# Four-level mixer on one core: level-1 attention with 32-row score pieces, a later context read, and two pieces of work moved

## The chip, the core and the metric

The kernel is one program on one core of a Trainium2 chip. The metric is the device time of one execution in microseconds (us); lower is better. In the text PE is the matrix engine (TensorE), PEld its weight loads, DVE the vector engine, ACT the scalar engine, POOL GpSimd and SP the engine whose queue issues most of the DMAs. PSUM is the memory that PE writes, in banks of 512 fp32 columns.

## What is computed

A residual stream `x` of 2048 tokens by 128 passes through four levels; each adds an attention and a feed-forward part. The parts that the change touches, cut from the reference:

```python
x = x + _L0_xattn_ref(_layernorm(x), ctx_768, ...)     # level-0 attention
x = x + _L0_ffn_ref(_layernorm(x), ...)                # ternary weights, int8 tokens, depthwise conv
x = x + _L1_xattn_ref(_layernorm(x), ctx_768, ...)
...
def _L1_xattn_ref(...):                # 32 sequences of 64 tokens, 4 heads of 32
    scores = jnp.einsum('bthd,bghd->bhtg', Q, K) / np.sqrt(DH)
    topv, topi = jax.lax.top_k(scores, 32)
    probs = jax.nn.softmax(topv, axis=-1)
    attn = jnp.zeros_like(scores).at[bi, hi, ti, topi].set(probs)
    attn_mean = attn.mean(axis=1)      # mean over the heads
    c_t = jnp.einsum('btg,bgd->btd', attn_mean, V)
    scale_in, shift_in = jnp.split(c_t @ W_film_in + b_film_in, 2, axis=-1)
    ...
    y = s4d(x, log_dt, A_re, A_im, ...)  # a convolution with a kernel made of exp(dt*A*l)
    ...
    xt = xt + h                          # a feed-forward part
    return layernorm(xt, g_norm_out, b_norm_out)
```

## The kernel before

The program is a row of stages, one after the other; each has a block per engine, and a stage starts when all engines have left the one before. Tokens lie in 16 tiles of 128 (`NT`), a tile holding two sequences of 64; some stages go by chunks of 4 tiles (`TC`, 4 chunks, `NC`). Within a stage each engine's order is the order in which the code issues, and semaphores join the engines. Nothing reorders it.

**Level-0 attention** (`stage_l0_xattn`, L372) runs a pipeline over the 16 tiles. DVE takes the maximum of a tile's scores (`maximum`, L536 and L538), shifts them (L544), divides the output (L549, L553) and adds it to `x` (L558). POOL makes `kspread`, the keys spread by head (L673), two tiles ahead, and adds a bias (L679). PE's scores of a tile wait for that tile's `kspread`.

**Level-0 feed-forward** (`stage_l0_ffn`, L821) runs by chunks. Its start on DVE: `S4dKernel.start_on_vector` (L729 to L741), the sums of absolute weights (L946, L947), the quantising of both weight matrices (L952 to L954, twice), the reciprocal standard deviation of the tokens and the product mean times rstd (L366, L305), then `quantized(0)` (L965 to L970). ACT normalises the first chunk (L315) when L305 is done, and raises it to integers (L1045) when L967 is done. `S4dKernel` (L694) computes the convolution kernel of level 1 on POOL in the same stage (L749, L752 and on), from a `dt` by ACT (L719) and two sines by ACT (L721, L722).

**Level-1 attention** (`stage_l1_attention`, L1100) runs over 16 tiles. For a tile, in order of need:
- PE: keys (L1157), the normalised tokens transposed (L1161), queries (L1165); ACT copies `kT`, `xnT`, `qT` out of PSUM (L1290, L1292, L1296).
- POOL: `kspread` (L1344), the keys of a sequence once per head with the other heads' rows zero.
- PE: scores (L1171), one matmul per sequence, 256 columns (4 heads by 64 keys).
- DVE: scores plus mask (L1246), four rounds of the eight largest and their removal (L1253, L1260), then `film_context` (L1238) of the tile before, then the kept exponentials, their sum and its inverse (L1268, L1269, L1271).
- POOL: probabilities (L1351); PE: values (L1178), the heads' mean by four accumulating matmuls against the identity (`p_at`, L1184); ACT copies it (`AT`, L1304); PE: context (`p_c`, L1191); DVE reads it in `film_context` (L1238); PE: FiLM matmul (L1445); ACT copies (L1452); POOL modulates (L1457 to L1462).

The wait of `film_context(t - 1)` stands in DVE's tile `t`, between the last removal and the exponentials:

```python
                    last.then_inc(taken_ready, 1)
                    if has(t, -1):
                        film_context(t - 1)
                    dve.wait_ge(exp_done, t + 1)
```

**The closing norm** (scratch `l1o`, L1664) comes after the level-1 feed-forward (`stage_l1_ffn`, L1573). It broadcasts gain and bias by PE (L1681, L1682) and then works by chunks: DVE normalises (L288), POOL adds the bias to `x` (L1693) and multiplies by the gain (L1696), DVE adds both (L1715) and `TileStore` takes the next norm's mean and variance (L341 to L349).

## Time and profile before

| | |
|---|---|
| median of 3 runs | 1196.51 us (1196.5 to 1196.58) |
| profiled execution | 1195.89 us |
| its span in the trace | 1194.2 us |
| mean granted PE clock (1 is 2.4 GHz) | 0.743 |
| PE, DVE, ACT, POOL busy | 785.8, 755.2, 405.2, 397.9 us |
| level-0 attention | 11.1 to 112.4 us |
| level-0 feed-forward | 112.4 to 222.1 us |
| level-1 attention | 222.1 to 396.2 us |
| level-1 convolution, feed-forward | 396.2 to 501.2 us |
| closing norm | 501.2 to 524.9 us |
| level-1 experts, levels 2 and 3 | 524.9 to 1194.2 us |

Stages follow one another, so the time is the sum of the stages, and each stage is read by itself. A busy PE is not a PE at its peak; its instructions take longer at the lower clock. A matmul in fp32 shows as two records.

### The profile page before, as it was taken

The page shows a single profiled execution, that of the slowest core. Times are in us where ns is not written, and L with a number is a line of the kernel's source. Part 1 is how long each engine was busy: PE and PEld are TensorE (multiplying, and loading weights), DVE is VectorE, ACT ScalarE, POOL GpSimd, SP SyncE. Part 2 cuts the span into 40 slices and gives each one's busy share as a digit, 9 for nine tenths or more (in the row PEclk, how much of TensorE's full clock was granted, in tenths as well). Part 3 has the DMA queues.
Part 4 walks back from the last instruction along what each step waited for, and adds up shares of the span by engine and source line. Part 5 has one row for each costly group of instructions (what it writes and reads, how often), then busy time and mean ns, then how long its engine had stood idle before and what let it go on. Part 6 is the DMA issues. An engine that isn't in the chain of part 4 may idle for free. (4 is left out here: it accounts for less than half of the span.)

```text
span 1194.2 us, 21152 instructions
## 1 busy us (share of the span) xinstructions
PE 785.8 (66%) x7623; PEld 576.9 (48%) x7633; DVE 755.2 (63%) x2348; ACT 405.2 (34%) x755; POOL 397.9 (33%) x517
## 2 busy tenths in 40 slices
PE   4884587467776868634489916545899999932232
PEld 2653343345554765432279804423578778720111
DVE  4997486686777144555558765675536556558985
ACT  3896531322222203212123222133344444422221
POOL 3444899143344210024624400000012122113553
PEclk9998798555555658855589955766979999975555
DMA  8400000011000005001164320000000000000000
GB/s 294 167 2 2 0 1 1 16 54 56 20 1 1 2 1 88 1 0 52 47 200 159 129 77 1 1 1 0 1 2 2 2 3 2 2 1 0 10 9 18
DMA packets 23418, 42.53 MB, mean 36 GB/s; under 512 B 2658, under 2 KB 13507, under 8 KB 22580
## 3 DMA queue, kind: packets, MB, share of 16 engines
q1 hardware_dynamic: 21044, 36.50, 9.4%
q0 software_dynamic: 2272, 4.69, 1.2%
q8 instruction: 62, 1.02, 0.3%
q14 instruction: 40, 0.33, 0.1%
HBM read 22.56 MB, written 8.40 MB: 26 GB/s over the span
## 5 line engine op out<-in xcount | busy, mean ns | idle before, releaser
L3002 POOL TENSOR_TENSOR l3x_probs<-l3x_E,l3x_inv 128x1024 f32<-128x1024 f32 x16 | 30.9, 1934 | 103.2 <-DVE l3x_inv L3041 103.2
L362 ACT ACT_TABLE_LOAD x9 | 11.5, 1283 | 144.2 <-PEq L151 144.2
L3027 DVE TENSOR_REDUCE l3x_top<-l3x_p_s 128x8 f32<-128x512 f32 x32 | 20.6, 686 | 59.5 <-PE l3x_p_s L2873 59.5
L2016 POOL DMA_INDIRECT moe_replies<-l1gb_inbox x39 | 38.6, 990 | 57.4 <-DVE l1gb_inbox L2151 52.9
L2105 ACT ACTIVATE l1gb_hidden<-l1gb_hidden 128x512 f32<-128x512 f32 x39 | 24.6, 630 | 72.1 <-DVE l1gb_hidden L2137 67.6
L2062 PE MATMUL l1gb_p_h<-l1gb_xT,l1gb_w_now 128*128 128x128 f32 x312 | 44.6, 288 | 6.3 <-issue 4.7
L673 POOL TENSOR_TENSOR l0x_kspread<-l0x_kT,l0x_groupmask 128x512 f32<-128x512 f32 x32 | 32.7, 1044 | 47.5 <-ACT l0x_kT L600 47.5
L917 PE MATMUL l0f_p_h<-l0f_hpad,l0f_taps 128*128 128x512 f32 x96 | 47.0, 639 | 0.0
L3364 PE MATMUL l3fb_p_h<-identity_bf,l3fb_hq 128*128 128x128 bf16 x64 | 8.3, 311 | 55.6 <-DVE l3fb_hq L3302 55.6
L2062 PEld LDWEIGHTS l1gb_p_h<-l1gb_xT,l1gb_w_now 128*128 128x128 f32 x312 | 39.5, 198 | 10.4 <-issue 8.9
L1171 PE MATMUL l1a_p_scores<-l1a_kspread,l1a_qT 128*64 128x256 f32 x64 | 17.5, 638 | 38.5 <-POOL l1a_kspread L1344 38.1
L2071 PE MATMUL l1gb_p_y<-params_l1w,l1gb_hidden 128*128 x312 | 41.1, 275 | 0.7 <-ACT l1gb_hidden L2105 0.7
L3008 POOL TENSOR_TENSOR l3x_xb<-x,out_bias_l_bo 128x128 f32<-128x128 f32 x16 | 7.3, 457 | 96.8 <-DVE x L3058 96.8
L1457 POOL TENSOR_TENSOR l_text<-l_text,l_film_spread 128x256 f32<-128x256 f32 x16 | 11.6, 724 | 82.9 <-ACT l_text L1452 82.9
L2137 DVE TENSOR_TENSOR l1gb_hidden<-l1gb_p_h,params_l1g 128x512 f32<-128x512 f32 x39 | 26.8, 688 | 19.2 <-issue 12.0
L2071 PEld LDWEIGHTS l1gb_p_y<-params_l1w,l1gb_hidden 128*128 128x128 f32 x312 | 37.9, 192 | 0.9 <-issue 0.9
L1260 DVE MATCH_REPLACE8 l1a_left<-l1a_best,l1a_left 128x64 f32<-128x64 f32 x192 | 37.9, 209 | 0.0
L2012 POOL DMA_INDIRECT moe_slots<-l1g_rows,l1g_slot_of x32 | 33.6, 1049 | 10.0 <-issue 10.0
L2853 PE MATMUL l3x_p_qk<-ctxT,params_l3x 96*128 96x128 f32 x256 | 33.9, 289 | 3.4 <-PEq L151 3.4
L3364 PEld LDWEIGHTS l3fb_p_h<-identity_bf,l3fb_hq 128*128 128x128 bf16 x64 | 6.2, 141 | 61.5 <-DVE l3fb_hq L3302 61.5
L3295 POOL TENSOR_TENSOR l3fb_h_a<-l3fb_h_a,l3fb_h_big 128x512 f32<-128x512 f32 x16 | 25.8, 1633 | 28.0 <-DVE l3fb_h_big L3289 28.0
L2862 PE MATMUL l3x_p_qk<-l3x_xnT,params_l3x 128*128 128x128 f32 x256 | 34.5, 291 | 0.6 <-ACT l3x_xnT L2946 0.6
(658 smaller groups left out, 2533.6 us busy)
## 6 DMA issues: line engine op xcount, KB each, us to landing
l1gb_w_now<-params_l1w SPq DMA_DIRECT2D x39, 256.0 KB, 2.3
params_l1w<-in_l1w SPq DMA_DIRECT2D x2, 2048.0 KB, 12.0
l_toeplitz<-s4d_lags SPq DMA_DIRECT2D x64, 64.0 KB
moe_slots<-l1f_blank SPq DMA_DIRECT2D x1, 2535.0 KB, 16.1
l1gb_inbox<-moe_slots SPq DMA_DIRECT2D x9, 260.0 KB, 5.1
params_l3x<-in_l3x SPq DMA_DIRECT2D x1, 2048.0 KB, 22.6
l1g_rows<-moe_replies SPq DMA_DIRECT2D x8, 256.0 KB, 5.1
params_l2x<-in_l2x SPq DMA_DIRECT2D x1, 1028.5 KB, 16.0
```

The costliest lines, as they stand in the source:

```text
L673: pool.tensor_tensor(kspread[:, b, :, :], wide(kT[:, b * S:(b + 1) * S].unsqueeze(1), [P, HG, S]), wide(groupmask[:].unsqueeze(2), [P, HG, ...
L917: last = pe.matmul(p_h[:, k, :].rearrange("p (b n) -> p b n", n=S), taps[:, 3 * k + side, :], hpad[:, k, :, side:side + S], start=(side == ...
L1260: last = dve.match_replace(left[:, h, :], best[:, r, h, :], src[:, h, :], TAKEN)
L2012: pool.indirect_dma_start(moe.slots[:, :], bass.IndirectOffsetOnAxis(slot_of[:, k, t:t + 1], 0), rows[:, t, k, :], None).then_inc(scattere ...
L2016: pool.indirect_dma_start(moe.replies[:, :], bass.IndirectOffsetOnAxis(inbox[:, j, D:D + 1].bitcast(I32), 0), outbox[:, j, :], None).then_ ...
L2062: last = pe.matmul(p_h[j % 2][:, k * P:(k + 1) * P], w1_now[j % AHEAD][:, k * P:(k + 1) * P], xT[j % 2][:], start=True, stop=True)
L2071: last = pe.matmul(p_y[j % 2][:, 0:D], g[j % 2][:, k * P:(k + 1) * P], w2[:, bass.ds(e * F + k * P, P)], start=(k == 0), stop=(k == K - 1))
L2137: dve.tensor_tensor(blocks(h[j % 2]), blocks(p_h[j % 2]), wide(w("b1")[:, bass.ds(e * K, K)].unsqueeze(2), [P, K, P]), ALU.add).then_inc(h ...
L2853: last = pe.matmul(p_qk[:, j, :], w("Wk", DC)[:, j * P:(j + 1) * P], core.ctxT[0:DC, t * P:(t + 1) * P], start=True, stop=True)
L2862: last = pe.matmul(p_qk[:, j, :], w("Wq")[:, j * P:(j + 1) * P], xnT[:], start=True, stop=True)
L3002: pool.tensor_tensor(Pn[:], E[:], wide(inv[:].rearrange("p a j -> p j a").unsqueeze(3), [P, J, 2, S]), ALU.mult)\
L3295: pool.tensor_tensor(self.a[:, at], self.a[:, at], self.big[:, at], ALU.add).then_inc(self.added, 1)
```

## The change

**Level-1 attention.** `kspread` and `ctile` go. A tile's scores become eight matmuls, one per sequence and head, of 32 rows, 64 columns in, 64 out; each head writes a PSUM bank of its own. The values become one matmul for both sequences. The mean over heads becomes eight 64-by-64 matmuls, two per head, whose results ACT copies into the two diagonal blocks of a 128-by-128 `AT` that POOL zeroes once; the context is then one matmul with `AT`. PE does the FiLM matmul of tile t-3 ahead of values and mean of tile t-1, and DVE reads the context of tile t-2 after the second round of tile t. The FiLM matmul has one PSUM bank instead of two.

**State kernel.** `S4dKernel` splits into methods. Its first part moves into level-0 attention: DVE's inverse after tile 2, its angles after tile 14, POOL's 14 operations of `decay_on_gpsimd` after the bias of tile 2 and a pair of halving operations after each of the tiles 4 to 9, ACT's exponential after tile 0, and its sines after the last tile.

**Start of level-0 feed-forward.** rstd and mean go ahead of the weights; the second matrix is quantised behind `quantized(0)`; PE waits for each matrix only where it uses it.

**Closing norm.** Gain and bias are broadcast at the start of the level-1 feed-forward; POOL adds the bias to `x` there, and DVE subtracts the mean and multiplies by the gain behind each chunk's store. The closing stage keeps one multiply-add per tile, then the statistics of all 16 tiles.

```diff
@@ level-0 attention, DVE and POOL
                     if t:
                         moments(t - 1)
+                    if t == 2:
+                        s4d.inverse_on_vector(dve)
+                    if t == NT - 2:
+                        s4d.angle_on_vector(dve)
...
                     with_bias(t)
+                    if t == 2:
+                        s4d.decay_on_gpsimd(pool)
+                    if 4 <= t < 4 + s4d.HALVINGS:
+                        s4d.halving_on_gpsimd(pool, 1)
@@ level-0 feed-forward, DVE
-                for n, (name, out) in enumerate((("w1T", wq1[:]), ("w2T", wq2[:].rearrange("p k n -> p (k n)")))):
+                def quantized_weights(n, name, out):
...
-                on_dve_rstd(dve)
-                norm.on_vector(dve)
...
+                quantized_weights(0, "w1T", wq1[:])
                 quantized(0)
+                quantized_weights(1, "w2T", wq2[:].rearrange("p k n -> p (k n)"))
@@ level-1 attention, PE
                     for b in range(2):
-                        last = pe.matmul(p_scores[b * S:(b + 1) * S, :, :], qT[:, b * S:(b + 1) * S], kspread[:, b, :, :],
-                                         start=True, stop=True)
+                        of = slice(b * S, (b + 1) * S)
+                        for h in range(H):
+                            rows = slice(h * DH, (h + 1) * DH)
+                            last = pe.matmul(p_scores[of, h, :], qT[rows, of], kT[rows, of], start=True, stop=True)
...
                     for h in range(H):
-                        last = pe.matmul(p_at[:], probs[:, h, :], core.ident[:], start=(h == 0), stop=(h == H - 1))
+                        for b in range(2):
+                            of = slice(b * S, (b + 1) * S)
+                            last = pe.matmul(p_at[of, :], probs[of, h, :], core.ident[of, of], start=(h == 0), stop=(h == H - 1),
+                                             skip_group_check=True)
...
-                    for b in range(2):
-                        last = pe.matmul(p_c[:, b * S:(b + 1) * S], v[:, b, :], AT[:, b * S:(b + 1) * S], start=True, stop=True)
-                    last.then_inc(c_done, 1)
+                    pe.matmul(p_c[:], v[:], AT[:], start=True, stop=True).then_inc(c_done, 1)
@@ level-1 attention, DVE
+                        if r == 1 and has(t, -2):
+                            film_context(t - 2)
                     last.then_inc(taken_ready, 1)
-                    if has(t, -1):
-                        film_context(t - 1)
@@ level-1 feed-forward: POOL, DVE
+                for c in range(NC):
+                    at = slice(c * TC, (c + 1) * TC)
+                    pool.tensor_tensor(core.x[:, at, :], core.x[:, at, :], wide(bias[:].unsqueeze(1), [P, TC, D]), ALU.add)\
+                        .then_inc(offset_added, 1)
...
+                    for t in range(c * TC, (c + 1) * TC):
+                        dve.scalar_tensor_tensor(text.data[:, t, :], text.data[:, t, :], text.mv[:, t, 0:1], gain[:],
+                                                 ALU.subtract, ALU.mult).then_inc(centered, 1)
@@ closing norm, DVE
+                for t in range(NT):
+                    dve.scalar_tensor_tensor(core.x[:, t, :], text.data[:, t, :], text.rstd[:, t:t + 1], core.x[:, t, :],
+                                             ALU.mult, ALU.add).then_inc(stored, 1)
```

How instructions now stand on the engines, at two places. PE's order in a steady tile of level-1 attention, before (names: `p_front` holds transposed tokens and queries, `p_at` the mean over heads, `p_c` the context):

```order
L1157 MATMUL l1a_p_k<-ctxT,params_l1x 128x128
L1161 MATMUL l1a_p_front<-identity,l1a_xn 128x128
L1178 MATMUL l1a_p_v<-params_l1x,l1a_ctile 64x128 x2
L1165 MATMUL l1a_p_front<-l1a_xnT,params_l1x 128x128
L1171 MATMUL l1a_p_scores<-l1a_kspread,l1a_qT 64x256 x2
L1184 MATMUL l1a_p_at<-identity,l1a_probs 64x128 x4
L1191 MATMUL l1a_p_c<-l1a_AT,l1a_v 128x64 x2
L1445 MATMUL l1a_p_film<-l_film_weights,l_film_ctxT 128x256
```

The same tile now:

```order
L1198 MATMUL l1a_p_front<-ctxT,params_l1x 128x128
L1200 MATMUL l1a_p_front<-identity,l1a_xn 128x128
L1205 MATMUL l1a_p_front<-l1a_xnT,params_l1x 128x128
L1213 MATMUL l1a_p_scores<-l1a_kT,l1a_qT 64x64 x8
L1476 MATMUL l1a_p_film<-l_film_weights,l_film_ctxT 128x256
L1220 MATMUL l1a_p_weigh<-params_l1x,ctxT 128x128
L1227 MATMUL l1a_p_weigh<-identity,l1a_probs 64x64 x8
L1234 MATMUL l1a_p_c<-l1a_AT,l1a_v 128x128
```

The values went behind the scores and next to the mean, FiLM went ahead of both, and fourteen matmuls became twenty-one, sixteen of them 64 by 64.

DVE's order at the start of the level-0 feed-forward, behind the two sums of weights, before:

```order
L949 TENSOR_SCALAR l0f_wmean<-l0f_p_y 128x2
L950 RECIPROCAL l0f_winv<-l0f_wmean 128x2
L952 TENSOR_SCALAR l0f_raised<-params_l0f,l0f_winv 128x512
L953 TENSOR_SCALAR l0f_raised<-l0f_raised 128x512
L954 TENSOR_SCALAR l0f_wq<-l0f_raised 128x512
L952 TENSOR_SCALAR l0f_raised<-params_l0f,l0f_winv 128x512
L953 TENSOR_SCALAR l0f_raised<-l0f_raised 128x512
L954 TENSOR_SCALAR l0f_wq<-l0f_raised 128x512
L366 RECIPROCAL x_rstd<-l0f_x_token_std 128x16
L305 SCALAR_TENSOR_TENSOR l0f_x_minus_mean_rstd<-x_mean_var,x_rstd 128x16
L958 TENSOR_SCALAR l0f_wstep<-l0f_wmean 128x2
L965 TENSOR_REDUCE l0f_peak<-l0f_x_xn 128x4
```

and now:

```order
L366 RECIPROCAL x_rstd<-l0f_x_token_std 128x16
L305 SCALAR_TENSOR_TENSOR l0f_x_minus_mean_rstd<-x_mean_var,x_rstd 128x16
L993 TENSOR_SCALAR l0f_wmean<-l0f_p_y 128x2
L994 TENSOR_SCALAR l0f_wstep<-l0f_wmean 128x2
L995 RECIPROCAL l0f_winv<-l0f_wmean 128x2
L998 TENSOR_SCALAR l0f_g<-params_l0f,l0f_winv 128x512
L999 TENSOR_SCALAR l0f_g<-l0f_g 128x512
L1000 TENSOR_SCALAR l0f_wq<-l0f_g 128x512
L1007 TENSOR_REDUCE l0f_peak<-l0f_x_xn 128x4
```

The row that ACT waits for to normalise (L305) stands ahead of the quantising, and one matrix is quantised ahead of the first chunk instead of two.

## Rows read from the trace of the kernel before

**Rows 1.** Windows of stages: level-1 attention (columns in the first line)

```profile
core 0: us, PE busy (x) PEld busy (x) DVE busy (x) ACT busy (x) POOL busy (x), PEclk, DMA share, GB/s
...
222.10:396.20 174.10, 118.67 (x437) 84.68 (x437) 122.11 (x862) 50.27 (x151) 71.84 (x135) 0.54 0.06 25
```

**Rows 2.** All instructions of line 1246, the score read, first on DVE

```profile
L1246 DVE TENSOR_TENSOR l1a_score<-l1a_p_scores,l1a_unseen x16: 408/410/425, 229.5 to 377.5; 128x256 f32<-128x256 f32 x16
```

**Rows 3.** Line 1238, `film_context`: what ended DVE's idle time (us, times)

```profile
  PE l1a_p_c L1191: 36.9, 15
```

**Rows 4.** Timeline of PE, one steady tile (start us, us, engine, line, operation)

```profile
300.64 1.12 PE L1171 MATMUL l1a_p_scores<-l1a_kspread,l1a_qT 128*64 128x256 f32 x4 [2.54 <-POOL l1a_kspread L1344]
301.51 1.91 PE L1184 MATMUL l1a_p_at<-identity,l1a_probs 128*64 128x128 f32 x8
303.82 1.08 PE L1191 MATMUL l1a_p_c<-l1a_AT,l1a_v 64*128 64x64 f32 x4 [0.40 <-issue]
304.84 1.22 PE L1445 MATMUL l1a_p_film<-l_film_weights,l_film_ctxT 128*128 128x256 f32 x2
...
306.63 1.12 PE L1178 MATMUL l1a_p_v<-params_l1x,l1a_ctile 96*64 96x128 f32 x4
307.67 0.80 PE L1165 MATMUL l1a_p_front<-l1a_xnT,params_l1x 128*128 128x128 f32 x2
```

**Rows 5.** Timeline of DVE, last tile of level-1 attention

```profile
385.08 0.18 DVE L1271 RECIPROCAL l1a_inv<-l1a_total 128x4 f32<-128x4 f32 x1
```

**Rows 6.** Timeline of the end of level-1 attention

```profile
394.84 0.45 POOL L1462 TENSOR_TENSOR l_mod<-l_mod,l_text 128x128 f32<-128x128 f32 x1
```

**Rows 7.** Timeline of ACT, the tile of rows 4

```profile
308.51 0.27 ACT L1296 COPY l1a_qT<-l1a_p_front 128x128 f32<-128x128 f32 x1 [0.36 <-PE l1a_p_front L1165]
```

**Rows 8.** Timeline of POOL in level-0 attention, one tile

```profile
42.89 2.04 POOL L673 TENSOR_TENSOR l0x_kspread<-l0x_kT,l0x_groupmask 128x512 f32<-128x512 f32 x2 [2.96 <-ACT l0x_kT L600]
```

**Rows 9.** Timeline of DVE in the same tile

```profile
42.90 1.07 DVE L538 SCALAR_TENSOR_TENSOR l0x_topc<-l0x_top,l0x_least 128x16 f32<-128x16 f32 x1
...
47.06 1.22 DVE L536 TENSOR_REDUCE l0x_top<-l0x_p_scores 128x16 f32<-128x1024 f32 x1
```

**Rows 10.** Timeline of POOL at the start of level-0 feed-forward

```profile
114.36 2.76 POOL L1091 TENSOR_TENSOR l0f_taps<-identity,params_l0f 128x1536 f32<-128x1536 f32 x1
117.09 0.47 POOL L749 TENSOR_SCALAR l0f_s4d_re<-params_l1s,l0f_s4d_dt 128x64 f32<-128x64 f32 x1
...
123.48 0.43 POOL L749 TENSOR_SCALAR l0f_s4d_t<-l0f_s4d_em 128x64 f32<-128x64 f32 x1
```

**Rows 11.** Timeline of DVE there

```profile
120.71 0.51 DVE L952 TENSOR_SCALAR l0f_raised<-params_l0f,l0f_winv 128x512 f32<-128x512 f32 x1
...
126.16 0.69 DVE L965 TENSOR_REDUCE l0f_peak<-l0f_x_xn 128x4 f32<-128x512 f32 x1 [1.74 <-ACT l0f_x_xn L315]
```

**Rows 12.** Timeline of ACT there

```profile
112.48 1.28 ACT L362 ACT_TABLE_LOAD   x1 [4.99 <-PEq L151]
...
127.37 1.65 ACT L1045 ACTIVATE l0f_raised<-l0f_x_xn,l0f_to_int,l0f_up 128x128 f32<-128x128 f32 x4 [1.34 <-DVE l0f_up L967]
```

**Rows 13.** Timeline of the closing norm

```profile
501.23 1.28 ACT L362 ACT_TABLE_LOAD   x1 [9.53 <-PEq L151]
...
523.85 0.17 DVE L349 TENSOR_SCALAR x_mean_var<-l1o_x_new_mv 128x8 f32<-128x8 f32 x1
```

**Rows 14.** Timeline of DVE in level-0 feed-forward, multiply-adds

```profile
189.81 1.12 DVE L985 SCALAR_TENSOR_TENSOR x<-l0f_p_y,l0f_deq,x 128x128 f32<-128x128 f32 x4
```

**Rows 15.** Timeline of DVE, statistics of 16 tiles in the convolution stage

```profile
439.42 3.19 DVE L1564 BATCH_NORM_STATS2 l1m_stats<-l_text 128x6 f32<-128x128 f32 x16
442.64 1.17 DVE L1568 BATCH_NORM_AGGREGATE l_text_mean_var<-l1m_stats 128x2 f32<-128x6 f32 x16
```

**Rows 16.** Timeline of PE in level-3 attention, 64-by-64 matmuls

```profile
905.12 1.16 PE L2873 MATMUL l3x_p_s<-l3x_kT,l3x_qT 64*64 64x64 f32 x64
...
911.46 1.16 PE L2904 MATMUL l3x_p_o<-l3x_PT,l3x_v 64*64 64x64 f32 x64
```

More of the change, by code:

```diff
@@ L762, in on_gpsimd, with halving_on_gpsimd, ts, tt @@
         tt(v["em1"], v["em1"], v["t1"], ALU.mult)
-        for _ in range(self.HALVINGS):
+        self.pool_done = st.n
+    def halving_on_gpsimd(self, pool, times):
+        v = self.v
+        st = Steps(pool, self.pool_steps, self.pool_done)
+        def ts(out, a, s1, s2, op0, op1=ALU.bypass):
+            st.done(pool.tensor_scalar(out, a, s1, s2, op0, op1))
+        def tt(out, x, y, op):
+            st.done(pool.tensor_tensor(out, x, y, op))
+        for _ in range(times):
             ts(v["t1"], v["em1"], 2.0, None, ALU.add)
             tt(v["em1"], v["em1"], v["t1"], ALU.mult)
+        self.pool_done += st.n
+    def on_gpsimd(self, pool):
+        v, w, NS = self.v, self.w, self.NS
+        qre, qim, pa, pb, kernel = self.qre, self.qim, self.pa, self.pb, self.core.kernel
+        st = Steps(pool, self.pool_steps, self.pool_done)
+        def ts(out, a, s1, s2, op0, op1=ALU.bypass):
+            st.done(pool.tensor_scalar(out, a, s1, s2, op0, op1))
+        def tt(out, x, y, op):
+            st.done(pool.tensor_tensor(out, x, y, op))
         pool.wait_ge(self.sines_ready, 2)
@@ L907, in second @@
                         pe.wait_ge(x_done, c * TC)
+                    else:
+                        pe.wait_ge(wq_ready, 2)
                     for i in range(TC):
@@ L1273, in _ @@
                 tiles(dve, body)
+                film_context(NT - 2)
                 film_context(NT - 1)
@@ L1296, in queries, with weighing @@
                     act.copy(qT[:], p_front[:, 2, :]).then_inc(qT_ready, 1)
-                def values(t):
-                    act.wait_ge(v_done, t + 1)
-                    act.copy(v[:], p_v[:]).then_inc(v_ready, 1)
-                def mean_probs(t):
+                def weighing(t):
                     act.wait_ge(A_turned, t + 1)
-                    act.copy(AT[:], p_at[:]).then_inc(AT_ready, 1)
+                    if t == 0:
+                        act.wait_ge(AT_blank, 1)
+                    for b in range(2):
+                        of = slice(b * S, (b + 1) * S)
+                        last = act.copy(AT[of, of], p_at[of, :])
+                    last.then_inc(AT_ready, 1)
+                    act.copy(v[:], p_v).then_inc(v_ready, 1)
                 def body(t):
@@ L1580, in stage_l1_ffn @@
         norm = Normed(core, s, TC, text)
+        gain, bias = s.sb("gain", [P, D]), s.sb("bias", [P, D])
         hT = s.sb("hT", [P, CH])
@@ L1633, in body @@
                     level2.on_tensor(pe, c + 1)
+                pe.matmul(p_y[:, 0, :], core.ones_row[:], core.row("l1_g_out"), start=True, stop=True)
+                pe.matmul(p_y[:, 1, :], core.ones_row[:], core.row("l1_b_out"), start=True, stop=True).then_inc(rows_done, 1)
                 turn(0)
@@ L1642, in _ @@
                 on_act_rstd(act)
+                act.wait_ge(rows_done, 1)
+                act.copy(gain[:], p_y[:, 0, :]).then_inc(rows_ready, 1)
+                act.copy(bias[:], p_y[:, 1, :]).then_inc(rows_ready, 1)
                 for c in range(NC):
@@ L1686, in _ @@
                 on_act_rstd(act)
-            @block.gpsimd
-            def _(pool):
-                def chunk(c):
-                    if has(c, -1, NC):
-                        pool.wait_ge(stored, (c - 1) * STORE_STEPS + 1)
-                    pool.tensor_tensor(xb[:], core.x[:, bass.ts(c, TC), :], wide(bias[:].unsqueeze(1), [P, TC, D]), ALU.add)\
-                        .then_inc(xb_ready, 1)
-                    pool.wait_ge(xn_ready, c + 1)
-                    pool.tensor_tensor(scaled[:], norm.xn[:], wide(gain[:].unsqueeze(1), [P, TC, D]), ALU.mult).then_inc(scaled_ready, 1)
-                pool.wait_ge(rows_ready, 2)
-                chunk(0)
-                with pool.Fori(1, NC) as c:
-                    chunk(c)
             @block.vector
```

217 lines of the change are left out of this document (102 added, 115 removed).

## The prediction

> **What bounds the kernel now.** I read four views: the windows of the stages, the idle time in front of single lines, the timelines of the places that the change touches, and the order of the instructions. Stages follow one another, so each edit is priced in its own stage and the prices are added. The sum is made against the profiled execution, 1195.89 us; the median of the runs is 1196.51, 0.6 more. A measurement of this kernel can tell about 0.2% (2.4 us) from no change.
>
> Level-1 attention is the longest of the stages touched: 174.1 us, PE at a mean clock of 0.54, DVE busy for only 122.1 [rows 1]. DVE reads scores 16 times, first at 229.5 and last at 377.5 [rows 2]: (377.48 - 229.54) / 15 = 9.86 us a tile. In 15 of them DVE stops in front of `film_context` for the context, 36.9 us in all, 2.46 a tile [rows 3]. In the same tile PE itself stands idle for 2.54 us, until POOL's `kspread` [rows 4]. So neither engine sets the pace; a ring does: POOL spreads the keys, PE scores, PE takes the mean behind the scores, ACT copies, PE makes the context, DVE reads it at the end of its tile. From 377.48 to 385.16, a last tile without the wait [rows 2, 5], DVE needs 7.68, and 7.78 with 0.1 until the next read. That is the floor that DVE sets.
>
> **Level-1 attention, part by part.** Removing `kspread` takes POOL out of the ring. The late read of the context (tile t-2 in the middle of tile t) gives the context more than a tile to arrive. What may still bound is PE's own ring, since its tile t begins when the context of the tile before is done. I build it from [rows 4]. The period there is 10.38; less the wait for `kspread`, 2.54, it is 7.84. Then:
> - Scores: four records of 256 columns took 0.87 (300.64 to 301.51). Now there are 16 records of 64 columns. Bounds: one at a time, by L1184 (eight records of 128 columns in 1.91 plus its gap, so 0.213 to 0.24 for one, half of it for 64 columns) 16 times 0.107 and 0.2 to end, 1.9 us; side by side, by L2873, where 64 records of 64 by 64 took 1.16 [rows 16], 0.018 each, doubled to 0.036 since the clock's levels 1.2 and 2.4 GHz lie a factor of two apart and rows 1 stand near the lower, 0.6. The pieces take different rows of PE, as in L2873, so I take 0.7: -0.17.
> - Mean: from 1.91 to 16 records of 64 columns, of which only two kinds of pieces can lie side by side: half of 16 times 0.107 and 0.5 around it, 1.35: -0.56. Bounds 0.7 and 1.9.
> - Context: one matmul instead of two, 1.02 to 0.51 (303.82 to 304.84): -0.51. Values likewise, 1.04 to 0.52, but they no longer fill the time in which ACT copies `kT` and `xnT` before the queries, some 0.65 with copies like [rows 7]: together +0.2.
> - The mean is copied in two pieces, with the values' copy behind it, where one copy left a gap of 0.40: +0.4. The copy of `qT` stands open in front of the scores: 0.27 and its start [rows 7], +0.35.
>
> Sum 7.84 - 0.17 - 0.56 - 0.51 + 0.2 + 0.4 + 0.35 = 7.55, just under DVE's 7.78. So DVE becomes the bound: 15 times (9.86 - 7.80) = -30.9. Behind the last tile the stage now takes from 377.48 to 395.29 [rows 6], 17.8; one context matmul, one values matmul and the shorter mean take about 1.9 off. **Term -32.8.** The ends are -35 (a shorter tail) and, with every piece one at a time, a ring of 7.55 + 1.2 + 0.55 = 9.3, which leaves 15 times (9.86 - 9.3) + 1.9 = -10.
>
> **State kernel in level-0 attention.** The 14 operations of the decay took 117.09 to 123.48, 6.4 us [rows 10]. POOL is idle for 2.96 in front of a pair of `kspread` [rows 8], so the pair behind the decay is 6.4 - 2.96 = 3.4 late. The pair of rows 8 ends at 44.93, and the maximum that needs its scores starts at 47.06 [rows 9]; about 1 us of that is slack. DVE stands busy without a gap there, so the rest, **+2.4**, is a shift of the whole pipeline. DVE's inverse (five operations) falls into that wait. The halvings go two per tile, about 0.9 with their gaps by the row at 123.48, into 2.96 of idle: nothing, and 0.9 for a tile where the cover is gone. The angles and the sines fall at the end, where DVE and ACT wait for the last tiles. Bounds 0 (slack of 3.4) and +6.4 (none).
>
> One thing POOL does to DVE shows here: the small L538 takes 1.07 beside the first half of `kspread`, which runs from 42.89 for half of 2.04 [rows 8, 9]. A DVE operation of that kind ends when POOL's does. A decay operation is 0.25 to 0.5 long, so this costs less than what `kspread` costs already: nothing more.
>
> **Start of level-0 feed-forward.** ACT begins to raise the first chunk at 127.37, 14.89 after the stage's first table load at 112.48 [rows 12]. Now: the load 1.28 and its square root 0.3, the reciprocal, then L305, which I expect held until POOL's taps end (117.12) as in the case above, so 4.85 after the start; three small operations, 0.65; one matrix, 1.5 (120.71 to 122.22 in [rows 11]); then `quantized(0)`, whose first operation starts 1.21 before the raise (126.16 to 127.37). 4.85 + 0.65 + 1.5 + 1.2 = 8.2, against 14.89: **-6.7**. The second matrix, 1.5, is quantised while ACT raises the chunk for 1.65 [rows 12] and PE turns it; if that cover fails, +1.5. If L305 is not held, -9.4.
>
> **Closing norm.** It takes from 501.23 to 524.02, 22.8 us [rows 13]. Now: load, square root, reciprocal 1.9; 16 multiply-adds at 0.26 (four in 1.12, overlapping [rows 14]) 4.2; statistics 3.2 and 1.2 [rows 15]; 10.5 in all: -12.3. The level-1 feed-forward gets two row matmuls and their copies in front (+0.85), and four multiply-adds of 1.1 per chunk on DVE, whose next normalisation waits behind them; PE is the busy engine there, so I take half, +2.3. POOL's four bias additions lie beside PE's work. **Term -9.1**; bounds -12 and -6.
>
> **Sum:** +2.4 - 6.7 - 32.8 - 9.1 = -46.2, so 1195.89 - 46.2 = 1149.7, and 0.6 more for a median: **1150**. The clock's grants fall differently over the later stages in a shifted program; I allow 4 us either way.
>
> **The rivals.**
> 1. *The small pieces take turns.* Ring 9.3 as above, DVE waits for scores instead of contexts, level-1 attention gains about 10 to 12 instead of 32.8: 1172. For it: PE in this stage runs at a clock near 0.5, its records are in one order, and 7.55 lies only 0.23 below DVE's floor. Against it: 64 by 64 pieces at 0.018 each [rows 16]. Part of it (0.5 us a tile) gives 1155. Chance 0.2.
> 2. *Pieces that write the same PSUM bank take turns.* The mean's two kinds of pieces write one bank, the scores' four go to four banks. Then the mean takes 1.9, the ring 8.1, and the stage 15 times 0.3 = 4.5 longer: 1154.5. Against it: L2904 in level 3, where pieces of different rows of PE write one bank, takes the same 1.16 for 64 as L2873, whose pieces write different ones [rows 16]. Chance 0.08. The Trainium skill, TensorEngine Tiling (Array Packing), "Restrictions and Gotchas", says that different row tiles cannot access the same PSUM bank at the same time; by that rule this rival, not the forecast, would hold, and the trace does not agree with it as a matter of time.
> 3. *Slower: every small matmul pays for its own weights.* A weight load of 64 columns would then stand open in front of each piece, some 0.2 (L1178's four records take 1.04 [rows 4]), so 32 records at 0.107 + 0.2 = 0.31 take 9.9 where 2.05 was counted, and the ring becomes 15.4: 15 times (15.4 - 7.8) = +114, 1264. It decides for slower from a ring of 7.8 + 46.2 / 15 = 10.9, that is from 0.17 for each record. Against it: L1184, with a load for each record pair, already gets 0.213 to 0.24 for 128 columns, and rows 16 get 0.018. Chance 0.03.
> 4. *Another wait replaces the context's.* ACT now copies in one order `kT`, `xnT`, `qT`, two normalised tiles, exponentials, FiLM, mean, values; if DVE waits at the end of its tile for exponentials that stand behind such a copy, half of the gain of this stage goes: 1166. For it: ACT's row of waits grew. Against it: its copies are 0.27 each and it is busy for 50.3 of 174 [rows 1]. Chance 0.1.
>
> **How the numbers follow.** The forecast (DVE bounds level-1 attention) has 0.58, the rivals 0.2, 0.08, 0.03, 0.1; 0.01 is left for an accident that cancels all. The forecast's own range is 1143 to 1156, from the bounds of the terms (-3 for an L305 that is not held, -2 for the tail, +4 for level 0, +3 for the norm, and the clock). The range of 8 in 10 has to take in rival 2, rival 4 and most of rival 1's cases, whose price is 1155 to 1172: 1142 to 1169. Faster by over 0.2% is every case but rival 3 and the accident: 0.96; within 0.2%: 0.01; slower: 0.03.
>
> **What would show it.** In the profile of the changed kernel: DVE's score reads 7.8 apart and no idle time in front of `film_context` or the scores (rival 1: DVE idle until scores; rival 4: until the exponentials). Eight score matmuls within about 0.7 and the mean within 1.35 (rivals 1 to 3: 1.9 and more). In level-0 attention, one `topc` of DVE about 2.4 late behind the decay and the stage that much longer. The raise of the first chunk about 8.2 after its stage's start. The closing stage 10.5 long. The forecast is wrong if level-1 attention does not shrink by 28 to 36, or if the other three parts together give less than 9 or more than 18.

## The result and the profile after

The changed kernel takes 1154.95 us (median of 4 runs, 1152.55 to 1156.11), the kernel before on the same chip 1196.55: ratio 0.9647, 95% interval [0.9629, 0.9664]. 1150 was forecast, 1142 to 1169 as the range. The profiled execution took 1154.63 us with a span of 1152.9, 41.3 less than the 1194.2 of before.

The windows of the stages, with the stages' own starts as bounds:

```profile
core 0: us, PE busy (x) PEld busy (x) DVE busy (x) ACT busy (x) POOL busy (x), PEclk, DMA share, GB/s
...
9.76:117.83 108.07, 82.05 (x1264) 56.95 (x1264) 80.07 (x141) 80.95 (x167) 49.46 (x81) 0.94 0.29 109
117.83:220.32 102.49, 68.99 (x271) 36.85 (x274) 66.77 (x121) 33.30 (x64) 79.30 (x112) 0.83 0.00 0
220.32:362.74 142.42, 89.57 (x693) 64.75 (x694) 122.08 (x862) 50.70 (x167) 50.74 (x88) 0.50 0.08 31
362.74:411.51 48.77, 41.90 (x544) 38.03 (x544) 15.12 (x49) 6.26 (x16) 5.08 (x4) 0.60 0.01 2
411.51:470.56 59.05, 46.72 (x224) 31.80 (x224) 35.11 (x128) 17.31 (x25) 10.50 (x9) 0.88 0.27 45
470.56:481.84 11.28, 0.00 (x0) 0.00 (x0) 8.71 (x49) 1.59 (x2) 0.00 (x0) 0.50 0.00 0
481.84:1152.90 671.06, 429.86 (x4883) 329.67 (x4890) 420.08 (x963) 214.62 (x332) 175.08 (x161) 0.76 0.10 32
```

| term | forecast | before, us | after, us | measured |
|---|---|---|---|---|
| level-0 attention | +2.4 | 101.33 | 108.07 | +6.7 |
| level-0 feed-forward | -6.7 | 109.70 | 102.49 | -7.2 |
| level-1 attention | -32.8 | 174.10 | 142.42 | -31.7 |
| level-1 feed-forward and closing norm | -9.1 | 80.20 | 70.33 | -9.9 |
| start, convolution, all behind | 0 (4 either way) | 728.87 | 729.59 | +0.7 |
| sum | -46.2 | 1194.2 | 1152.9 | -41.3 |

The row of level-1 attention answers to [rows 1]: DVE is busy for the same 122 us, the stage is 31.7 shorter, and PE now runs at 0.50, the lower of its levels, throughout. All its score reads, and the context reads:

```profile
L1287 DVE TENSOR_TENSOR l1a_score<-l1a_p_scores,l1a_unseen x16: 408/408/425, 227.4 to 345.6; 128x256 f32<-128x256 f32 x16
its engine sat idle before it (us, times) until:
  PE l1a_p_scores L1213: 2.6, 1
```

```profile
L1279 DVE SCALAR_TENSOR_TENSOR l_film_ctxT<-l1a_p_c,text_mask x16: 260/291/292, 246.4 to 357.8; 128x128 f32<-128x128 f32 x16
its engine sat idle before it (us, times) until:
  PE l1a_p_c L1234: 4.1, 1
```

The period is (345.6 - 227.4) / 15 = 7.88 where it was 9.86 [rows 2]. The 36.9 us in front of the context [rows 3] have become one wait of 4.1 behind the last tile. The exponentials wait for no engine: their group (16 of them, 6.8 us busy, 426 ns each) has 1.7 us idle in front of it, 0.1 a tile, without a releaser:

```profile
L1309 DVE SCALAR_TENSOR_TENSOR l1a_E<-l1a_left,l1a_E 128x256 f32<-128x256 f32 x16 | 6.8, 426 | 1.7
```

DVE bounds the tiles, as forecast. PE in one steady tile, which answers to [rows 4] (the tile now holds twenty-two matmuls; the twenty-one of the order above is a miscount):

```profile
298.63 0.52 PE L1213 MATMUL l1a_p_scores<-l1a_kT,l1a_qT 32*64 32x64 f32 x16 [1.06 <-DVE l1a_score L1287]
299.08 1.22 PE L1476 MATMUL l1a_p_film<-l_film_weights,l_film_ctxT 128*128 128x256 f32 x2
300.10 0.63 PE L1220 MATMUL l1a_p_weigh<-params_l1x,ctxT 96*128 96x128 f32 x2
300.66 1.12 PE L1227 MATMUL l1a_p_weigh<-identity,l1a_probs 64*64 64x64 f32 x16
302.69 0.76 PE L1234 MATMUL l1a_p_c<-l1a_AT,l1a_v 128*128 128x128 f32 x2 [0.91 <-ACT l1a_v L1349]
```

The eight score matmuls take 0.45 to the start of FiLM (0.7 was forecast, 1.9 if they took turns), the mean 1.12 (1.35; 1.9), and PE now waits for DVE to have read the scores. That wait of 1.06 holds an estimated 0.4 that the copy of `qT` costs anyway, so PE's ring is, by estimate, about 7.2 us: 0.7 below DVE's tile, where the forecast had 7.55. Rivals 1 to 3 are out by these rows, rival 4 by the exponentials above.

### The profile page after: what moved, and what is told of

Read it like the earlier page. It is cut to its first block and busy times, and to the rows that moved or that the text cites. A ratio compares the mean times of both kernels' runs of the same rounds, so it can differ in the third digit from the quotient of the medians.

```text
span 1152.9 us, 21605 instructions
## 1 busy us (share of the span) xinstructions
PE 759.1 (66%) x7879; PEld 558.0 (48%) x7889; DVE 754.1 (65%) x2346; ACT 404.7 (35%) x772; POOL 371.6 (32%) x466
## 5 line engine op out<-in xcount | busy, mean ns | idle before, releaser
L3025 POOL TENSOR_TENSOR l3x_probs<-l3x_E,l3x_inv 128x1024 f32<-128x1024 f32 x16 | 30.9, 1932 | 103.3 <-DVE l3x_inv L3064 103.3
L362 ACT ACT_TABLE_LOAD x9 | 11.5, 1283 | 142.8 <-PEq L151 142.8
L2085 PEld LDWEIGHTS l1gb_p_h<-l1gb_xT,l1gb_w_now 128*128 128x128 f32 x312 | 39.5, 198 | 11.8 <-issue 10.1
L2876 PEld LDWEIGHTS l3x_p_qk<-ctxT,params_l3x 96*128 96x128 f32 x256 | 32.6, 206 | 3.6 <-issue 3.6
L2905 PE MATMUL l3x_p_o<-params_l3x,ctxT 96*64 96x512 f32 x128 | 32.5, 630 | 1.3 <-DVE l3x_oT L3076 1.3
## 6 DMA issues: line engine op xcount, KB each, us to landing
params_l3x<-in_l3x SPq DMA_DIRECT2D x1, 2048.0 KB, 22.3
```

Of the source, the lines that this page charges most:

```text
L2085: last = pe.matmul(p_h[j % 2][:, k * P:(k + 1) * P], w1_now[j % AHEAD][:, k * P:(k + 1) * P], xT[j % 2][:], start=True, stop=True)
L2876: last = pe.matmul(p_qk[:, j, :], w("Wk", DC)[:, j * P:(j + 1) * P], core.ctxT[0:DC, t * P:(t + 1) * P], start=True, stop=True)
L2905: last = pe.matmul(p_o[a * S:(a + 1) * S, b, :, :], core.ctxT[0:DC, t * P + b * S:t * P + (b + 1) * S], wv[:, a, :], start=True, stop=True)
L3025: pool.tensor_tensor(Pn[:], E[:], wide(inv[:].rearrange("p a j -> p j a").unsqueeze(3), [P, J, 2, S]), ALU.mult)\
```

## What the miss in level-0 attention is

The forecast had the stage 2.4 longer; it is 6.7 longer. POOL's last decay operation and the delayed `kspread`:

```profile
44.38 0.32 POOL L770 TENSOR_TENSOR s4d_em<-s4d_em,s4d_t 128x64 f32<-128x64 f32 x1
44.78 2.04 POOL L680 TENSOR_TENSOR l0x_kspread<-l0x_kT,l0x_groupmask 128x512 f32<-128x512 f32 x2
```

PE, which waits for it, and the granted clock in stretches of 3 us (columns as above):

```profile
46.97 1.98 PE L462 MATMUL l0x_p_scores<-l0x_kspread,l0x_qT 64*64 64x512 f32 x8 [2.05 <-POOL l0x_kspread L680]
...
50.11 1.91 PE L481 MATMUL l0x_p_probsT<-identity,l0x_E 128*128 128x128 f32 x8
```

```profile
42.00:45.00 3.00, 2.09 (x58) 1.52 (x58) 2.90 (x6) 2.34 (x5) 2.41 (x8) 1.00 0.07 22
45.00:48.00 3.00, 1.03 (x8) 0.33 (x8) 1.05 (x3) 1.85 (x4) 2.23 (x3) 0.75 0.00 0
48.00:51.00 3.00, 3.00 (x18) 2.12 (x11) 1.92 (x3) 0.52 (x2) 0.63 (x1) 0.50 0.00 0
51.00:54.00 3.00, 2.27 (x23) 1.92 (x25) 1.19 (x3) 1.94 (x5) 2.48 (x5) 0.50 0.02 5
54.00:57.00 3.00, 3.00 (x56) 1.68 (x48) 1.34 (x3) 2.28 (x4) 0.00 (x0) 0.54 0.00 0
```

The lateness was forecast: PE stands idle for 2.05. What was not: PE ran at 2.4 GHz until then, and behind the idle time it is granted 1.2 GHz for some 10 us, with its matmuls at nearly twice their length. PE is then late for two more tiles. DVE's small operation `topc` (L538) comes once a tile. Its first and last start in the next line lie three tiles and 22.3 us apart, where three undisturbed tiles take 15.8:

```profile
L538 DVE SCALAR_TENSOR_TENSOR l0x_topc<-l0x_top,l0x_least x4: 174/490/1020, 36.3 to 58.6; 128x16 f32<-128x16 f32 x4
```

Experiments 3, 5, 6, 7, 9 and 11 contain the same level-0 attention, so there are seven profiles of it. In each, PE stands idle there (1.6 to 2.35 us) and falls to 1.2 GHz. The stretch lasts 3.4 us in experiments 7 and 11, 6.8 in 5 and 6, and 10.2 in 3, 9 and the first profile; the three tiles lose 4.2, 4.7 to 4.9, and 6.2 to 6.5. The stage as a whole takes 105.6 to 109.6 in these seven. The first four experiments put this and level-1 attention to the test.

**1. The decay in five pieces.**

```diff
-                    if t == 2:
-                        s4d.decay_on_gpsimd(pool)
-                    if 4 <= t < 4 + s4d.HALVINGS:
+                    if 2 <= t < 7:
+                        s4d.decay_on_gpsimd(pool, t - 2)
+                    if 7 <= t < 7 + s4d.HALVINGS:
```

> Edit: the 14 operations of the decay on POOL go three per tile behind the bias of tiles 2 to 6 instead of 14 at once behind tile 2, the halvings behind tiles 7 to 12. Level-0 attention took 108.05 us with the change and 101.33 before. Theory A (the decay in one piece holds a pair of kspread back, PE stands idle for 2.05 and then runs at the lower clock for some 8 us): three operations, about 1.3 us, fit into the 2.96 us that POOL is idle in a tile, PE never waits, the granted clock stays at 1.0, and level-0 attention falls to 101 to 102, the whole kernel by 5.5 to 6.5. Rival B (the pipeline has no slack for any work on POOL or DVE there; what is added is paid wherever it stands): the stage stays within 1 us of 108. Rival C (only DVE's five inverse operations, 1.4 us, are paid for in any case): it falls to about 103.

Measured: 1153.22 us, ratio to before 0.9626 [0.961, 0.9642]; the stage took 106.00. In the tiles concerned it went as theory A has it: the clock stays at 1.00 from 42 to 60 us, and they lose 1.1, about DVE's inverse. The stage met none of the three forecasts. One early tile took 1.6 longer, which also happens in runs where nothing differs up to there (experiments 3 and 9), and the end of the stage fell to the lower clock. 106.00 lies within the 105.6 to 109.6 of the unedited stage, and with the feed-forward behind it the two stages take 211.1, where the six profiles with both stages unedited have 209.5 to 212.1. The whole can't be told from the changed kernel either. The tiles gained, and no gain shows in the stages or in the whole.

**2. PE kept busy through the wait.**

```diff
                     values(t)
+                    if t == 4:
+                        pe.wait_ge(qT_ready, t + 2)
+                        for _ in range(9):
+                            pe.matmul(p_in[:, 3, :], core.ident[:], core.ident[:], start=True, stop=True)
                     if t + 1 < NT:
                         scores(t + 1)
```

> Edit: nine matmuls of 128 by 128 into an unused part of PSUM are put on PE in front of the scores that wait for the late kspread, so that PE works through most of the wait; nothing of the delay itself is changed. Theory A (about half of the loss of 6.7 us is the lateness, the other half the lower clock that follows PE's idle time): the granted clock stays near 1.0 from 47 to 55 us, the matmuls behind the wait take half of what they took (the eight records of scores 1.0 instead of 2.0, the transposes of the probabilities 1.0 instead of 1.9), and the stage falls from 108.05 to between 104.0 and 105.5. Rival B (the loss is lateness alone, the clock only shows it): the clock changes and the stage stays within 0.7 of 108.

Measured: 1152.15 us, ratio 0.9617 [0.96, 0.9634]; the stage took 105.92. PE with the filling (L521), and its clock:

```profile
45.48 2.27 PE L521 MATMUL l0x_p_in<-identity 128*128 128x128 f32 x18
47.68 1.09 PE L462 MATMUL l0x_p_scores<-l0x_kspread,l0x_qT 64*64 64x512 f32 x8
...
49.36 1.04 PE L481 MATMUL l0x_p_probsT<-identity,l0x_E 128*128 128x128 f32 x8
```

```profile
45.00:48.00 3.00, 2.90 (x29) 2.46 (x28) 1.65 (x5) 2.49 (x4) 2.78 (x4) 1.00 0.00 0
48.00:51.00 3.00, 2.62 (x23) 1.73 (x15) 2.09 (x3) 1.09 (x4) 1.22 (x2) 1.00 0.02 5
51.00:54.00 3.00, 2.44 (x65) 1.47 (x65) 2.85 (x6) 2.97 (x6) 1.90 (x4) 1.00 0.00 0
```

```profile
L542 DVE SCALAR_TENSOR_TENSOR l0x_topc<-l0x_top,l0x_least x4: 176/854/1019, 36.9 to 55.4; 128x16 f32<-128x16 f32 x4
```

The delay is the same, PE stays at 1.00, the scores take 1.09 instead of 1.98 and the transposes 1.04 instead of 1.91. From one `topc` to the next the tiles here take 6.55, 6.61 and 5.28, where the changed kernel has 6.56, 7.41 and 8.34, and an undisturbed tile 5.28: 2.6 lost instead of 6.5. So the forecast's +2.4 is the price of the lateness, and the other 3.9 is the clock (1.6 to 3.9 over the seven profiles). Theory A holds for the tiles. The stage missed its range, since its end fell to the lower clock here too: 105.92 lies within the spread of the unedited stage, and the two stages together took 211.1 here as well, so no gain shows there.

## Where level-1 attention's gain comes from

**3. The context read early again.**

```diff
-                        if r == 1 and has(t, -2):
-                            film_context(t - 2)
                     last.then_inc(taken_ready, 1)
+                    if has(t, -1):
+                        film_context(t - 1)
```

> Edit: the changed kernel with DVE's context read put back to where it stood before (tile t-1, behind the last removal in tile t); the small pieces stay. It tells how much of level-1 attention's gain of 31.6 us comes from the late read. Theory A (the small pieces and the end of kspread alone shorten the chain so that the context comes nearly in time): DVE idles 0 to 0.8 us a tile in front of the read, level-1 attention grows by 0 to 12 us over 142.5. Rival B (the late read is what gives the gain): DVE idles 1.5 to 2.5 a tile there, the stage grows by 22 to 32.

Measured: 1152.24 us, ratio 0.9618 [0.9602, 0.9634]; level-1 attention 139.28. Neither theory had this sign: without the late read the stage is 3.1 us **shorter**. DVE at the end of a tile, in the experiment:

```profile
304.89 0.28 DVE L1279 SCALAR_TENSOR_TENSOR l_film_ctxT<-l1a_p_c,text_mask 128x128 f32<-128x128 f32 x1
305.09 0.41 DVE L1309 SCALAR_TENSOR_TENSOR l1a_E<-l1a_left,l1a_E 128x256 f32<-128x256 f32 x1
```

The context is there in time, and its read stands where DVE would wait for its own last removal: the period is 7.73, and a steady tile takes 7.70. In the middle of the rounds the read covers no such wait: the period is 7.88, and in the changed kernel itself the first two tiles, which read no context, take 7.73 and 7.70 and all later ones 7.90. That is 15 times 0.15 = 2.3; the rest lies behind the last tile, where two contexts were still to be read.

**4. Only the late read, in the kernel before.** The edit is that of the diff, in the old kernel.

> Edit: the kernel before with one thing of the change alone: DVE reads the context of tile t-2 after the second round of tile t; kspread and all matmuls stay as they were. Theory A (kspread, PE and the context are one ring, which POOL and PE set at about 9.9 us a tile wherever DVE reads it): the wait moves from the read to another place, the period stays at 9 to 9.9, level-1 attention falls by 0 to 12 from 174.1. Rival B (the late read breaks the ring by itself): the period falls to 7.9 to 8.3 and the stage by 22 to 30.

Measured: 1197.38 us, ratio 0.9994 [0.998, 1.0009]; level-1 attention 175.13, period 9.63: theory A, though the stage did not fall at all. What ended the idle time in front of DVE's exponentials (L1268), of its score read (L1246), and of PE's scores (L1171):

```profile
  ACT l1a_E L1317: 16.7, 12
```

```profile
  PE l1a_p_scores L1171: 14.1, 12
```

```profile
  POOL l1a_kspread L1345: 41.4, 15
```

Of the 36.9 in front of the context 8.6 are left, behind the last tile; 16.7 now stand in front of the exponentials and 14.1 in front of the score read. PE still waits 2.8 a tile for `kspread`.

**7. The matmuls of before behind the scores, late read kept.**

```diff
-                    pe.matmul(p_v, core.ctxT[0:DC, bass.ts(t, P)], w("Wv", DC), start=True, stop=True)
+                    for b in range(2):
+                        pe.matmul(p_v[:, b, :], core.ctxT[0:DC, t * P + b * S:t * P + (b + 1) * S], w("Wv", DC), start=True, stop=True)
...
+                        last = pe.matmul(p_at, probs[:, h, :], core.ident[:], start=(h == 0), stop=(h == H - 1))
...
-                    pe.matmul(p_c[:], v[:], AT[:], start=True, stop=True).then_inc(c_done, 1)
+                    for b in range(2):
+                        last = pe.matmul(p_c[:, b * S:(b + 1) * S], v[:, b, :], AT[:, b * S:(b + 1) * S], start=True, stop=True)
```

> Edit: the changed kernel, late read and small score pieces kept, with values, mean and context in the matmuls of before (two, four over all 128 rows, two). It asks what the fewer and smaller matmuls behind the scores are worth. PE's own ring measures 7.2 us a tile with the change (period 7.88 less the 0.7 that PE waits for DVE in front of the scores). Theory A (PE's ring bounds as soon as it is longer than DVE's 7.9): the mean costs 0.8 more, values and context 0.5 each, one copy 0.2 less, the ring becomes 8.8, the period 8.6 to 9.0, level-1 attention grows from 142.4 to 153 to 160. Rival B (the whole gain comes from the end of kspread, the matmuls have slack): the period stays below 8.1 and the stage below 146.

Measured: 1155.82 us, ratio 0.9663 [0.9636, 0.9691]; level-1 attention 144.33, period 7.90. Rival B by its numbers, but not by its reason. The same 110 us of the stage, in the experiment and then in the changed kernel:

```profile
235.00:345.00 110.00, 85.72 (x536) 64.37 (x535) 103.72 (x741) 35.66 (x120) 39.99 (x68) 0.62 0.09 37
```

```profile
235.00:345.00 110.00, 73.61 (x600) 54.91 (x599) 103.71 (x741) 39.11 (x136) 39.62 (x68) 0.50 0.09 37
```

PE has more to do and is granted a mean of 0.62 instead of 0.50; part of its matmuls take the shorter time, and the longer ring still fits into DVE's tile. The price that I gave the larger matmuls does not show here: the two tiles that lie wholly at 0.50 take 7.89 and 7.90 as well. In experiment 9, with the same matmuls and the early read, two tiles in a row at 0.50 take 8.98 each, as my ring of 8.8 would have it, and two at 0.78 take 7.70. So the price fits the lower clock, and the clock did not stay there.

**9. The pieces alone**: experiments 3 and 7 together.

> Edit: of the change to level-1 attention only the scores from 32-row pieces (with the end of kspread) and the order of PE are kept; values, mean and context are in the matmuls of before, and DVE reads the context early again. Theory A (the ring went through POOL's kspread, and cutting it there is the whole gain): DVE's period 7.7 to 8.3, level-1 attention 139 to 147. Rival B (the pieces need the larger matmuls or the late read beside them): DVE waits for the context again, 1 us or more a tile, period 8.6 to 9.5, the stage above 152.

Measured: 1160.22 us, ratio 0.9684 [0.9665, 0.9703]; level-1 attention 148.38, period 8.25; DVE waits 11.5 us for the context, in 12 tiles:

```profile
  PE l1a_p_c L1233: 11.5, 12
```

It lies between the theories, nearer to A. The six versions of the stage together:

| level-1 attention, us | read early | read late |
|---|---|---|
| `kspread`, old matmuls | 174.1 | 175.1 |
| pieces, old matmuls behind | 148.4 | 144.3 |
| pieces, new matmuls behind | 139.3 | 142.4 |

The scores from pieces, with the end of `kspread` and PE's new order, give 25.7 of the 31.7 by themselves; what the order alone gives was not tried. With them the late read brings 4.1 more and the fewer matmuls 9.1; together with the second the first is not needed, and costs 3.1. The rows do not stand at one clock (0.59 in experiment 9, 0.62 in 7, 0.50 in the last row), so part of a difference may be the clock's.

## The other two parts

**5. The taps later.** Start of the level-0 feed-forward in the changed kernel: DVE's L305 beside POOL's taps, and ACT's first raise:

```profile
119.75 2.74 DVE L305 SCALAR_TENSOR_TENSOR l0f_x_minus_mean_rstd<-x_mean_var,x_rstd 128x16 f32<-128x16 f32 x1
...
122.42 0.15 DVE L993 TENSOR_SCALAR l0f_wmean<-l0f_p_y 128x2 f32<-128x2 f32 x1
```

```profile
119.71 2.75 POOL L1135 TENSOR_TENSOR l0f_taps<-identity,params_l0f 128x1536 f32<-128x1536 f32 x1
```

```profile
117.83 1.28 ACT L362 ACT_TABLE_LOAD   x1 [3.45 <-PEq L151]
...
125.65 1.65 ACT L1089 ACTIVATE l0f_raised<-l0f_x_xn,l0f_to_int,l0f_up 128x128 f32<-128x128 f32 x4 [1.48 <-DVE l0f_up L1009]
```

The raise comes 7.82 behind the table load (8.2 forecast, 14.89 before), and L305 was held until the taps' end, as forecast.

```diff
+                pool.wait_ge(up_ready, 1)
                 pool.tensor_tensor(taps[:], wide(core.ident[:].unsqueeze(1), [P, K * 3, P]),
```

> Edit: POOL makes the taps of the convolution after DVE has made the first chunk's scale, not ahead of it. In the changed kernel DVE's product mean times rstd takes 2.74 us, until POOL's taps end, where the same operation takes 0.2 to 0.3 without such a neighbour. Theory A (the two engines exclude each other there, as the prediction had it): the operation falls to 0.2 to 0.4, ACT begins to raise the first chunk 5.2 to 5.6 us behind the stage's first table load instead of 7.8, DVE's second quantising is held for up to 2.75 us instead, which ACT and PE cover, and the start of the convolution comes 1.5 to 2.5 us earlier. Rival B (the long operation is DVE's own, or the taps now hold up the second matrix and the first hidden rows): the convolution starts within 0.5 us of where it did.

Measured: 1151.02 us, ratio 0.961 [0.9586, 0.9633]; the stage took 101.65. DVE now:

```profile
120.24 0.17 DVE L305 SCALAR_TENSOR_TENSOR l0f_x_minus_mean_rstd<-x_mean_var,x_rstd 128x16 f32<-128x16 f32 x1
...
124.03 2.86 DVE L999 TENSOR_SCALAR l0f_g<-l0f_g 128x512 f32<-128x512 f32 x1
```

L305 falls from 2.74 to 0.17, and it is now a step of the second quantising, unneeded until later, that is held for 2.86. The raise comes 5.25 behind the load, and the convolution starts 11.8 behind it instead of 14.4: theory A. Of these 2.6 the stage shows 0.8 against the first profile, and 3.5 against experiment 11; the whole is 4.6 below experiment 11 on the same chip. The Trainium skill, SBUF — State Buffer, section "SBUF: two separate sides", describes a port pair that DVE and GpSimd share and that one of them holds for a whole instruction; 2.74 against 0.17 for the same operation agrees with it. L999, at 0.43 and 2.86, has one tensor input; the section names such an operation only in a performance mode that uses two ports, and whether it ran in one no run here shows.

**6. The closing norm as it was.** The edit puts the old level-1 feed-forward and closing stage back.

> Edit: the changed kernel with the level-1 feed-forward and the closing norm as they were before. Theory A (the parts are priced in their own stages and add up): feed-forward and closing norm together grow by 9.8 us, as the profiles before and after differ, and the whole by 8 to 12. Rival B (part of the gain is given back, since the stages behind start with the same work): the whole grows by less than 6.

Measured: 1162.78 us, ratio 0.9709 [0.9685, 0.9733]; the two stages took 78.8, 8.4 more than in the changed kernel, and the whole grew by 7.2 (against experiment 11, on the same chip). That is just under theory A's 8 and above rival B's 6: the old feed-forward took 55.1 here and 56.5 in the profile of before. The new closing stage itself:

```profile
470.56 1.28 ACT L362 ACT_TABLE_LOAD   x1 [10.73 <-PEq L151]
...
472.49 4.29 DVE L1732 SCALAR_TENSOR_TENSOR x<-l_text,l_text_rstd,x 128x128 f32<-128x128 f32 x16
476.69 3.19 DVE L1736 BATCH_NORM_STATS2 l1o_stats<-x 128x6 f32<-128x128 f32 x16
479.80 1.15 DVE L1739 BATCH_NORM_AGGREGATE x_mean_var<-l1o_stats 128x2 f32<-128x6 f32 x16
```

It ends 10.4 behind its start (10.5 forecast).

## Versions that beat both

**8. All that helped, together**: the decay in pieces, DVE's inverse behind the second quantising, the early read, the late taps.

> Edit: a version meant to beat both: the decay spread as in the first experiment, DVE's inverse moved behind the second quantising of level-0 feed-forward, the context read early as in the third, the taps late. Theory A (each gain stands in its own stage): level-0 attention 102 to 104.5, level-0 feed-forward 2 us less than in the changed kernel at the same clock grants, level-1 attention 139.3, and the whole 5 to 10 us below the changed kernel, 1145 to 1150. Rival B (what is gained ahead is lost to the clock's grants behind): above 1151.

**10. The same without POOL's share in level-0 attention.**

```diff
+                s4d.decay_on_gpsimd(pool)
+                s4d.halving_on_gpsimd(pool, s4d.HALVINGS)
                 s4d.on_gpsimd(pool)
```

> Edit: the combined version, but decay and halvings go back to POOL in level-0 feed-forward, where POOL had 12 us to spare before the change; only the exponential, the angles and the sines stay in level-0 attention. Theory A (POOL has no cheap place in level-0 attention, and has one in the feed-forward): level-0 attention returns to 101 to 102, the granted clock stays at 1.0 in its tiles, the feed-forward stays within 1 us of the combined version's 101.8, and the whole falls by 1 to 3 to 1143.5 to 1145.5. Rival B (POOL's chain, 11.6 longer and begun later, now ends the feed-forward): that stage grows by 2 or more and the whole does not fall.

**11. The changed kernel again.**

> The changed kernel itself, unedited, on the same chip as the two others, for a comparison beside the same runs of the kernel before. Theory A (the profiled execution is typical): median 1153 to 1156, level-0 attention 107 to 109 with a stretch at the lower clock behind the decay. Rival B (that stretch was an accident of one execution): level-0 attention 104 to 105 with the clock at 1.0 throughout.

| | median, us | ratio to before | level-0 attention | feed-forward | level-1 attention |
|---|---|---|---|---|---|
| 8, combined | 1146.54 (5 runs) | 0.9573 [0.9553, 0.9593] | 103.68 | 101.77 | 139.28 |
| 10, decay in the feed-forward | 1145.67 (6 runs) | 0.9573 [0.9551, 0.9595] | 102.78 | 101.75 | 139.28 |
| 11, changed kernel | 1155.59 (5 runs) | 0.9658 [0.9642, 0.9673] | 105.81 | 105.17 | 142.42 |

Versions 8 and 10 are some 9 to 10 us faster than the changed kernel, and can't be told apart. Version 8 came out within theory A's ranges for the whole and both attentions. But its pieces of decay did not keep the clock up: PE stood idle for 1.19 in the middle of a tile's values, with no releaser that the profile shows, and the lower clock followed until 49.2 us; the three tiles lost 3.1:

```profile
45.55 0.27 PE L471 MATMUL l0x_p_v<-l0x_value_weights,ctxT 97*64 97x64 f32 x2 [1.19 <-issue]
```

```profile
46.00:48.00 2.00, 2.00 (x9) 0.39 (x6) 0.19 (x1) 0.38 (x2) 0.00 (x0) 0.50 0.00 0
```

In 10 the clock stays at 1.00 through level-0 attention:

```profile
9.77:112.55 102.78, 79.04 (x1264) 54.98 (x1264) 79.47 (x136) 80.87 (x168) 40.74 (x56) 1.00 0.30 114
112.55:214.30 101.75, 70.45 (x274) 37.82 (x274) 66.84 (x126) 33.39 (x63) 89.15 (x138) 0.82 0.00 0
```

and POOL's 89 us still fit into the feed-forward, which takes as long as in version 8. So moving POOL's operations out of it brought nothing. What helped that stage is then the order of its start and the transfer of ACT's and DVE's small operations; which of the two was not tried. Theory A of version 10 holds for the clock and the feed-forward; its 102.78 and its fall of 0.9 in the whole are short of what it forecast. In run 11 the stretch at the lower clock behind the decay was there again, but shorter (0.53 from 48 to 51 us and 1.00 after), and the tiles lost 4.2 where the first profile lost 6.5: the median is theory A's, and the stage's 105.81 lies between the two theories.

## Why the prediction was right, and where it was not

- **What bounds the tiles, right.** A ring through POOL's `kspread` set 9.86, DVE sets 7.88 now (7.80 forecast). The term of -32.8 measured -31.7. The floor of 7.78 was read a little off: by its row [rows 5] L1271 ends at 385.26 and not at 385.16, and a tile takes 7.70 with the read at its end and 7.90 with the read in the middle. The tiles gave -29.8 for the -30.9 forecast, the rest -1.9 as forecast. That the late read belongs to the gain is wrong: by experiments 3 and 4 it brings nothing alone and costs 3.1 beside the rest (it brings 4.1 only where the pieces stand with the old matmuls). The sentence that "the late read of the context gives the context more than a tile to arrive" is true, and was not needed.
- **The small pieces, right in direction, and smaller still**: 0.45 and 1.12, for 0.7 and 1.35. Pieces that lie in different rows of PE and write different partitions of one bank (the mean) did not take turns: 16 records in 1.12 are 0.07 each, where the prediction's estimate for one at a time is 0.107. So the rule on banks that the prediction took from the Trainium skill (TensorEngine Tiling (Array Packing), "Restrictions and Gotchas") shows no cost in time here for pieces on different partitions; pieces that write the same partitions of one bank were not tried.
- **Start of the feed-forward and closing norm, right**: -7.2 and -9.9 for -6.7 and -9.1. The raise came 7.1 earlier (7.82 for 14.89), and the closing stage and the feed-forward moved by -12.4 and +2.6, where -12.3 and +3.15 were forecast. Yet the state kernel's term in front of it took much or all of the feed-forward's gain back: the two level-0 stages together went from 211.0 to 210.6, where -4.3 was forecast (the old code also shows 215.1, in experiment 4).
- **The step that failed** is in the state kernel's term: "DVE stands busy without a gap there, so the rest, +2.4, is a shift of the whole pipeline". The shift is 2.6 by experiment 2; the term measured 6.7 in the first profile and 4.1 to 8.2 over the seven, of which some 1.7 in the longest is the early tile named in experiment 1. PE's idle time of 2.05 was followed by a stretch at 1.2 GHz (3.9 of the 6.5 that the tiles lost in the first profile). The forecast had counted a wait of PE as a wait and nothing more. The Trainium skill, TensorE: Matmul & The Clock Gate, section "HAM oscillation — how this bites in real kernels", describes a kernel whose matmuls start at the lower clock behind every wait for data; the fall from 1.00 to 0.50 behind 2.05 us of idle time here agrees with it in kind, as a single wait and a shorter one than the page's.
- **The clock's 4 us either way, right as an allowance**: all stages that the change does not touch differ by +0.7 together. Of the 4.9 between -46.2 and -41.3, 4.3 are the state kernel's term.

## What to carry to other kernels

A wait of two microseconds on PE, in a stage that runs it at 2.4 GHz, cost about two to three times its length here: price the matmuls behind it at the lower clock, and see whether the late work can go where PE does not wait for it. Cutting it into pieces kept the clock up in experiment 1 and not in 8. In a ring of engines, take the slow member out before moving the reader: the read moved alone only moved the wait. And a reader belongs where its engine would stand for a latency of its own anyway.
